# Propagation rounds over a second, shorter list of edges, a bitonic sort that swaps in place, and dense passes as loops, in a four-layer graph network

## The chip, the cores and the metric

One core of a Trainium2 chip runs the whole program. The metric is device time in microseconds (us): the median of three executions, 7498.3 (7497.25 to 7500.32). The profile comes from one further execution, which took 7505.7 us.

The engines are TensorE (PE), VectorE (DVE), ScalarE (ACT), GpSimd (POOL) and SyncE (SP). ACT and SP issue plain DMAs here; POOL issues indirect DMAs, which gather or scatter one row for each of the 128 partitions.

## What is computed

A graph of N = 100000 nodes with D = 32 features and E = 50000 edges, sorted by destination, passes four layers, each with a residual and a layer norm. The change touches work of the first and the third.

```python
edge_index = jnp.stack([src, dst])
x = _layernorm(x + _L0_gnn_ref(x, L0_gnn_beta, src, dst), axis=-1)
x = _layernorm(x + _L1_gnn_ref(x, L1_gnn_W1, ..., edge_index), axis=-1)
x = _layernorm(x + _L2_gnn_ref(x, edge_index), axis=-1)
x = _layernorm(x + _L3_gnn_ref(x, src, dst, edge_attr_3, edge_attr_10, edge_weight, 100000, ...), axis=-1)
```

The third layer propagates ten times over the edges. An edge brings the features of its destination (col) back to its source (row):

```python
deg = jnp.maximum(jax.ops.segment_sum(ones, row, num_segments=n), 1.0)
w = jax.lax.rsqrt(deg[row] * deg[col])
h = x
out = h
for _ in range(K):          # K = 10, BETA = 0.9, ALPHA = 0.1
    msg = w[:, None] * out[col]
    out = jax.ops.segment_sum(msg, row, num_segments=n)
    out = out * BETA + h * ALPHA
```

A node without outgoing edges keeps ALPHA * h after the first step. So only edges whose destination has an outgoing edge need a new value in later steps, and of these only those whose source has an incoming edge are read again.

## The kernel before

The edges lie as 128 partitions x J = 392 columns (EP = 50176 slots). An edge-wise pass runs over 14 chunks of C = 28 columns; a node-wise ("dense") pass over 25 chunks of 4096 nodes (37 with the edges' own rows). Sums over the edges of a node are scans along the partition's columns, followed by a carry from partition to partition: PE transposes the last column (`carries_pe`), DVE scans the 128 values, PE transposes them back, and DVE adds the carry chunk by chunk (the correction).

Stages follow each other with a barrier between; each has its own semaphores. Those that the change and the prediction touch:

- **Stage 1** (from line 601). POOL gathers x for both ends of every edge, 784 indirect DMAs (line 292). Meanwhile DVE makes the dense pass of x (`dense_dve`, line 221), sorts the edges by source, joins the sorted sources to the destinations by a merge and its way back (lines 752 to 754: a copy and two masked copies per step), and then takes dot products chunk by chunk as the gathers land (lines 846 and 847). The sort is bitonic over 65536 keys with values: K and V are 128 x 512 each, held twice, and `compare` (lines 697 to 703) writes from one copy to the other with seven instructions over 256 columns. Its 136 steps are written out; for strides above a partition, 14 PE transposes turn the tiles.
- **Stages 5 to 7** make the second layer: edge MLP with batch norm, in which DVE takes values out of PSUM and their statistics (lines 1188 and 1139), and the row finish (`finish_rows`, line 367), which corrects, normalises and stores rows with an extra column; its first two chunks are written out and the other twelve are a loop.
- **Stage 8** (from line 1252). SP stores X2, waits for a tile of zeros, sets UL and half of G to zero (line 1258, 8 DMAs each) and then stages the column indices for POOL (line 266), all on one queue. POOL gathers T2 rows, 392 indirect DMAs (line 273), and DVE scales and scans them. When the last has landed, the carry goes from partition to partition, DVE makes flags and places, corrects 14 chunks (lines 1348 and 1349), ACT puts rows together for U and SP stores them and the sums in G. DVE then builds the list of core edges (those that are read again): in each partition they move to the front by distances of 1, 2, 4 ... 256 columns, nine steps of four index instructions and four masked copies (lines 1369 to 1374). Their number per partition gives nb, the number of chunk pairs.
- **Stage 10** (lines 1432 to 1552). The list is worked in chunks of CB = 14 columns. A first pass fetches U rows (values and the place in the list from which the next value comes); then seven rounds follow (KSTEPS - 3). In a round DVE adds the carry to each chunk (lines 1524 and 1525), SP stores it to UL, POOL fetches 14 columns per chunk from UL by index tiles that SP stages ahead (two slots), DVE multiplies, adds and scans. A round can't start to fetch before all chunks are stored. At the end 14 columns per chunk are added to G by indirect DMAs that accumulate (line 1450).
- **Stage 11** gathers G for all edges (392 indirect DMAs, line 292), with a dense pass of T2 on DVE beside it (37 chunks), and the final stage begins with a dense pass of 25 chunks of the third layer's result (lines 231 to 240).

The core edges of these inputs are 7658, at most 83 in a partition; nb is 3, so the list has 6 chunks, 84 columns.

## Time and profile before

| | |
|---|---|
| median of 3 executions | 7498.3 us (7497.25 to 7500.32) |
| the profiled execution | 7505.7 us, span 7503.8 us |
| busy: PE, DVE, ACT, POOL | 990.8 (13%), 3999.5 (53%), 306.3 (4%), 4997.2 (67%) us |
| DMA moved | 281.45 MB, mean 38 GB/s |
| stage 1: gathers, dense pass, sort, join, dots | 34 to 1131 us |
| stage 8 with its tail | 2721 to 3362 us |
| stage 10 | 3362 to 4649 us |
| stage 11 | 4649 to 5212 us |
| final stage | 5780 to 7504 us |

The shares of busy time are averages over stages that are bound by different engines, and an engine that waits in one stage may set the end of another. What an edit is worth is read from the stage in which it lies: which wait ends last there, and what the other engines have to spare. In a timeline row the first number is the start, the second the length, and the brackets hold the idle time before it and what ended it.

### The profile page before, as it was taken

To read this page: it belongs to the slowest core of one execution; us is meant where nothing else is said; L and a number is where in the kernel's file an instruction comes from. 1 tells how busy PE (TensorE), PEld (TensorE's weight loads), DVE (VectorE), ACT (ScalarE), POOL (GpSimd) and SP (SyncE) were. 2 spreads that over 40 slices of the span, in tenths; PEclk is the share of its full clock that TensorE was granted. 3 is DMA by queue.
4 is the path that set the end of the run, shared out by engine and by line. 5 is a ranking of instruction groups with operands and counts; after the bars stand their busy time and mean duration, and the time that the engine had idled before them with its cause. 6 is when DMAs were issued, how large, how long until landed. Compare 5 with 4: busy or idle time off the path is not lost. (4 is left out here: it accounts for less than half of the span.)

```text
span 7503.8 us, 19020 instructions
## 1 busy us (share of the span) xinstructions
PE 990.8 (13%) x2150; PEld 456.9 (6%) x2150; DVE 3999.5 (53%) x4651; ACT 306.3 (4%) x555; POOL 4997.2 (67%) x4689
## 2 busy tenths in 40 slices
PE   0000000000001100000000000000000055655553
PEld 0000000000000000000000000000000022222221
DVE  8988608432322921152222222952222889999996
ACT  0000001000000100000000000000000000011110
POOL 6777770577776037736656657786777767777774
PEclk9999999855555555555555555555555578877776
DMA  4100000122221030022332333631001400000000
GB/s 139 26 12 16 16 12 25 48 59 53 59 53 26 23 122 13 13 76 18 18 24 18 18 17 43 162 70 10 10 10 30 138 15 15 17 18 18 17 15 11
DMA packets 228328, 281.45 MB, mean 38 GB/s; under 512 B 102204, under 2 KB 186798, under 8 KB 227870
## 3 DMA queue, kind: packets, MB, share of 16 engines
q0 software_dynamic: 159104, 74.86, 11.1%
q10 hardware_dynamic: 35136, 130.31, 4.9%
q1 hardware_dynamic: 34014, 75.62, 2.6%
q14 instruction: 67, 0.55, 0.0%
q8 instruction: 7, 0.11, 0.0%
HBM read 140.74 MB, written 141.90 MB: 38 GB/s over the span
## 5 line engine op out<-in xcount | busy, mean ns | idle before, releaser
L1423 POOL DMA_INDIRECT slot<-UL,islot x588 | 597.9, 1017 | 396.4 <-DMA islot<-dstS 209.1
L273 POOL DMA_INDIRECT slot<-T,islot x392 | 412.5, 1052 | 434.5 <-DMA islot<-dstS 310.7
L989 POOL DMA_INDIRECT R<-T,srcS x392 | 405.5, 1035 | 365.0 <-SPq L976 245.9
L1770 PE MATMUL psw<-w2g,HT 128*128 128x512 f32 x784 | 487.2, 778 | 424.3 <-DVE R L1955 424.3
L1681 POOL DMA_INDIRECT out_rows<-slot,sidxD x392 | 415.5, 1060 | 180.8 <-issue 139.7
L1703 POOL DMA_INDIRECT R<-T,srcD x392 | 423.4, 1080 | 166.7 <-issue 155.8
L292 POOL DMA_INDIRECT R<-G,srcD x392 | 443.7, 1132 | 127.1 <-issue 119.1
L303 POOL DMA_INDIRECT T<-slot,islot x392 | 412.4, 1052 | 145.4 <-issue 123.2
L292 POOL DMA_INDIRECT R<-in_x,srcD x392 | 421.7, 1076 | 130.5 <-issue 119.1
L292 POOL DMA_INDIRECT R<-in_x,dstD x392 | 427.6, 1091 | 119.4 <-issue 119.4
L1703 POOL DMA_INDIRECT R<-T,dstD x392 | 413.8, 1056 | 120.5 <-issue 120.5
L989 POOL DMA_INDIRECT R<-T,dstS x392 | 399.0, 1018 | 119.4 <-issue 119.4
L1532 DVE TENSOR_TENSOR frep<-slot,tab 128x448 f32<-128x448 f32 x42 | 38.8, 924 | 711.3 <-DMA slot<-UL,islot 711.3
L1173 DVE STREAM_TRANSPOSE slot<-R 128x896 f32<-128x896 f32 x14 | 15.6, 1111 | 723.6 <-DMA R<-T,dstS 723.6
L1782 PE MATMUL psx<-w2g,HT 128*128 128x384 f32 x784 | 302.5, 529 | 338.2 <-ACT HT L1811 300.2
L1975 DVE TENSOR_REDUCE T<-R 128x192 f32<-128x3072 f32 x98 | 327.6, 3343 | 0.2
L1306 DVE TENSOR_TENSOR valid<-slot,degrow 128x28 f32 x14 | 2.9, 207 | 496.2 <-DMA slot<-T,islot 496.2
L338 PE MATMUL pst<-ident,vec 128*32 128x128 f32 x9 | 3.5, 393 | 1846.1 <-DVEq L1537 983.6
L1770 PEld LDWEIGHTS psw<-w2g,HT 128*128 128x128 f32 x784 | 191.7, 256 | 704.0 <-issue 670.5
L1980 DVE TENSOR_REDUCE T<-R 128x256 f32<-128x2048 f32 x98 | 223.1, 2277 | 0.2
L477 DVE TENSOR_TENSOR slot<-t_l,rstd_l 128x896 f32<-128x896 f32 x14 | 15.3, 1092 | 324.0 <-DMA T<-slot,islot 323.9
L1950 DVE TENSOR_TENSOR R<-psw,sds 128x1536 f32<-128x1536 f32 x98 | 171.5, 1750 | 21.6 <-PE psw L1770 19.5
(498 smaller groups left out, 4368.1 us busy)
## 6 DMA issues: line engine op xcount, KB each, us to landing
R<-T ACTq DMA_DIRECT2D x72, 528.0 KB, 3.7
T<-R ACTq DMA_DIRECT2D x60, 528.0 KB, 3.1
T<-R ACTq DMA_DIRECT2D x36, 512.0 KB, 3.8
T<-slot SPq DMA_DIRECT2D x28, 462.0 KB, 2.5
R<-in_x ACTq DMA_DIRECT2D x24, 512.0 KB, 3.2
R<-T ACTq DMA_DIRECT2D x24, 512.0 KB, 3.5
out_rows<-R ACTq DMA_DIRECT2D x24, 512.0 KB, 3.0
UL<-R SPq DMA_DIRECT2D x42, 224.0 KB, 1.9
```

Source lines behind the costliest of these rows:

```text
L273: pool.indirect_dma_start(slots[q][:, o:o + width], None, t, bass.IndirectOffsetOnAxis(ap=islots[q][:, n * C + j:n * C + j + 1], axis=0), ...
L292: pool.indirect_dma_start(into[:, j * width:(j + 1) * width], None, table, bass.IndirectOffsetOnAxis(ap=index[:, j:j + 1], axis=0), bounds ...
L303: pool.indirect_dma_start(table, bass.IndirectOffsetOnAxis(ap=islots[q][:, j:j + 1], axis=0), slots[q][:, j * width:(j + 1) * width], None ...
L989: pool.indirect_dma_start(into[c % 3][:, j * T1W:(j + 1) * T1W], None, T1, bass.IndirectOffsetOnAxis(ap=index[:, e:e + 1], axis=0), bounds ...
L1423: pool.indirect_dma_start(slots[q][:, j * width:(j + 1) * width], None, table, bass.IndirectOffsetOnAxis(ap=islots[q][:, j:j + 1], axis=0) ...
L1681: pool.indirect_dma_start(out, bass.IndirectOffsetOnAxis(ap=sidxD[:, c * C + j:c * C + j + 1], axis=0), slots[c % 2][:, o:o + D], None, bo ...
L1703: pool.indirect_dma_start(ring[b % RING][:, o:o + D], None, T3, bass.IndirectOffsetOnAxis(ap=index[:, b * C + j:b * C + j + 1], axis=0), b ...
L1770: full = nc.tensor.matmul(psw[:, g * 512:(g + 1) * 512], HT[q][:, t * P:(t + 1) * P], w2g[:, g * 896:g * 896 + 512], start=True, stop=True)
L1782: full = nc.tensor.matmul(psx[:, g * 512:g * 512 + 384], HT[q][:, t * P:(t + 1) * P], w2g[:, g * 896 + 512:(g + 1) * 896], start=True, sto ...
L1950: v.tensor_tensor(o[:, :, 0:n].rearrange("p j (g w u) -> p j g w u", w=8, u=u), w[:, :, 0:n].rearrange("p j (g w u) -> p j g w u", w=8, u= ...
L1975: ch.tick(v.tensor_reduce(T48[:, t * 192:(t + 1) * 192], pr1.rearrange("p (m u) -> p m u", u=16), AX, ALU.add))
L1980: ch.tick(v.tensor_reduce(T64[:, t * 256:(t + 1) * 256], pr2.rearrange("p (m u) -> p m u", u=8), AX, ALU.add))
```

## The change

- **A second list.** After one pass over the first list (now fetching G rows), its 6 chunks are added to G at once, and stored to a table V1 (33 words: value and next place). A second list is built from the first in the same way: core edges whose destination has an outgoing core edge. It is worked in chunks of CB2 = 7 columns: a pass that fetches V1, then six rounds (KSTEPS - 4) over UL, then a second accumulating scatter. The second list is built on DVE between the first two chunks of the first scatter and the others.
- **The first list is built earlier.** Stage 8 splits its loop of 7 chunk pairs (1, 1 and 5) and puts the list work between; flags that need the row of the destination come with T2 (one more column, the place), which is worked out in the batch-norm stage (`places` and `placed`). U, its rows on ACT and their stores are gone; the sums are stored to G chunk by chunk. V1 is set to zero by nine DMAs behind those of UL and G.
- **The sort** holds K and V side by side, once. `swap` compares, copies the lower halves of both aside and exchanges with two masked copies over 512 elements. Steps up to 512 elements are written out (45 swaps); the seven higher merges are one loop with 16 swaps each (112), always seven strides across partitions, with keys offset by group. Each transpose of both tiles goes through one PSUM tile.
- **Dense passes** of stages 1, 11 and the final one become loops over chunk pairs (`dense_turns`); that of T2 in the second layer stays written out.

```diff
 KSTEPS = 10
-UW = D + 1
 T1W = D + 1
-T2W = D + 1
+T2W = D + 2
+VW = D + 1
 CB = 14
+CB2 = 7
+CW2 = CB2 * D
+NCB2 = J // CB2
+LAND = 512
 CW = CB * D
 NCB = J // CB
 ALPHA, BETA = 0.1, 0.9
...
-    U = nc.dram_tensor("U", (EP + 1, UW), F32, kind="Internal").ap()
+    V1 = nc.dram_tensor("V1", (EP + 1, VW), F32, kind="Internal").ap()
...
+        def dense_turns(dve, ch, s, din, dout, tmp, small, turns, total_rows=N):
...
+            full = total_rows // NODES_CH
+            assert full % 2 == 0
+            chunk(0, 0, P, 0, True)
+            chunk(0, 1, P, 1, True)
+            dve.sem_inc(turns, 1)
+            with ch.loop(1, full // 2, 8) as i:
+                for q in range(2):
+                    chunk(i, q, P, i * 2 + q)
+            chunk(full // 2, 0, width(full, total_rows), full)
...
-                    dense_dve(dve, ch, ds_, din, dout, tmp, small, ALLK)
+                    dense_turns(dve, ch, ds_, din, dout, tmp, small, turns1)
...
+                    def swap(stride, looped=False):
+
+                        n = SORTW // 2 // stride
+                        both = KV.rearrange("p (h n t s) -> p h n t s", h=2, t=2, s=stride)
+                        kept = held[:, 0:SORTW].rearrange("p (h n s) -> p h n s", h=2, s=stride)
+                        flag = above[:, 0:SORTW // 2]
+                        flags = flag.rearrange("p (a n s) -> p a n s", a=1, s=stride).broadcast_to([P, 2, n, stride])
+                        ch.tick(v.tensor_tensor(flag.rearrange("p (n s) -> p n s", s=stride), both[:, 0, :, 0], both[:, 0, :, 1],
+                                                ALU.is_gt))
+                        ch.link(v.tensor_copy(kept, both[:, :, :, 0]))
+                        if looped:
+                            dve.sem_inc(turns1, 1)
+                        ch.link(v.copy_predicated(both[:, :, :, 0], flags, both[:, :, :, 1]))
+                        if looped:
+                            dve.sem_inc(turns1, 1)
+                        ch.link(v.copy_predicated(both[:, :, :, 1], flags, kept))
+
+                    def direct():
...
+                    with ch.loop(0, LOG - 9, 74) as i:
+                        ch.link(v.tensor_single_scalar(bits, place, 1, ALU.bitwise_and))
+                        ch.link(v.tensor_single_scalar(place, place, 1, ALU.logical_shift_right))
+                        direct()
+                        ch.link(v.tensor_scalar(offs, group[:, :], float(1 << 18), None, ALU.mult))
+                        ch.link(v.tensor_tensor(K, K, offs, ALU.add))
+                        transpose(i * 2 + 1)
+                        for b in range(6, -1, -1):
+                            swap(1 << b, True)
+                        transpose(i * 2 + 2)
+                        for b in range(8, -1, -1):
+                            swap(1 << b, True)
+                        ch.link(v.tensor_tensor(K, K, offs, ALU.subtract))
+                        ch.link(v.tensor_single_scalar(group[:, :], group[:, :], 1, ALU.logical_shift_right))
...
+                    def places():
+
+                        dve.wait_ge(emptied, NCH)
+                        ch.link(v.tensor_scalar(live, posd[:, :], float(EP), None, ALU.is_lt))
...
+                        dve.sem_inc(cs[0], 1)
+
+                    def placed():
+
+                        carries_dve(ch, cs, 4, 1, ATS, pst, psb, ccol[:, :], ALU.mult, ALU.max, 0.0)
+                        ch.link(v.scalar_tensor_tensor(e_, FS[:, :], ccol[:, :], e_, ALU.mult, ALU.max))
+                        ch.link(v.tensor_tensor(x_, x_, e_, ALU.max))
+                        ch.link(v.tensor_scalar(y_, x_, 0.0, None, ALU.is_gt))
+                        ch.tick(v.tensor_copy(pair[:, 0:2 * J:2], rho[:, :]))
...
+                        if c == PLACED:
+                            places()
+                        if c == PLACED + 2:
+                            placed()
...
+                    rows = V1[0:EP, :].rearrange("(p j) f -> p (j f)", p=P)
+                    for n in range(0, VW, 4):
+                        w = min(4, VW - n) * J
+                        sp.dma_start(rows[:, n * J:n * J + w], tab[:, 0:w]).then_inc(blanked, 16)
...
+                    def chunks(first, end):
+
+                        with ch.loop(first, end, 12) as i:
+                            for q in range(2):
+                                c = i * 2 + q
+                                k = i - first if first else i
+                                dve.wait_ge(got[q], k * (16 * C) + 16 * C * (first + 1))
+                                dve.sem_inc(loops, 1)
+                                row = rows3(slots[q][:, 0:C * T2W], T2W)
+                                v.tensor_copy(R1[:, bass.ds(c * C + IPS * J, C)], row[:, :, D + 1])
...
+                    chunks(0, 1)
+                    ch.link(v.tensor_scalar(mcol[:, :], g_[:, J - 1:J], -1.0, float(J), ALU.mult, ALU.add))
+                    dve.sem_inc(counted, 1)
...
+                    for b in range(4):
+                        distance(ch, b, masks[b])
+                        shift(ch, b, masks[b], (fields[0], fields[2], fields[3]))
+                    chunks(1, 2)
+                    for b in range(4, STEPS):
+                        distance(ch, b, masks[b])
+                        shift(ch, b, masks[b], (fields[0], fields[2], fields[3]))
+                    close_list(ch, fields, iseg, iback, spot(INSIDE))
+                    dve.wait_ge(topped, 1)
+                    count_pairs(ch, psk, 2 * CB, nbi)
+                    chunks(2, HALF)
+                    dve.sem_inc(cs[0], 1)
...
-            LOOPS = KSTEPS - 3
...
+            LOOPS = KSTEPS - 4
...
-                            fetch(pool, q, U, UW, limit)
...
+                            for j in range(CB):
+                                pool.indirect_dma_start(slots[q][:, j * D:(j + 1) * D], None, G,
+                                                        bass.IndirectOffsetOnAxis(ap=islots[q][:, j:j + 1], axis=0),
+                                                        bounds_check=limit, oob_is_err=False).then_inc(got[q], 16)
...
+                                                        slots[q][:, j * VW:j * VW + D], None, bounds_check=2 * EP,
...
+                    pool.wait_ge(listed, 1)
+                    nb2 = pool.value_load(nbi2[0:1, 0:1], min_val=2, max_val=NCB2 // 2)
+                    for q in range(2):
+                        pool.wait_ge(kept[q], nb * 16)
+                        pool.sem_inc(begun, 1)
+
+                    def fetch(q, table, width):
+
+                        for j in range(CB2):
+                            pool.indirect_dma_start(slots[q][:, LAND + j * width:LAND + (j + 1) * width], None, table,
+                                                    bass.IndirectOffsetOnAxis(ap=islots[q][:, C + j:C + j + 1], axis=0),
+                                                    bounds_check=limit, oob_is_err=False).then_inc(got2[q], 16)
...
+                            fetch(q, V1, VW)
+                    with pool.Fori(1, LOOPS + 1) as t:
+                        pool.wait_ge(stored, t * nb2 * 32)
+                        pool.sem_inc(begun, 1)
+                        with pool.Fori(0, nb2) as i:
+                            for q in range(2):
+                                pool.wait_ge(staged2[q], t * nb2 * 16 + i * 16 + 16)
+                                pool.sem_inc(begun, 1)
+                                fetch(q, UL, D)
...
+                            sp.dma_start(V1v[:, bass.ds(c * (CB * VW), CB * VW)], slots[q][:, 0:CB * VW]).then_inc(kept[q], 16)
...
+                    ch.link(v.scalar_tensor_tensor(core2, ipS[:, :], float(EP), core, ALU.is_lt, ALU.mult))
+                    ranks(ch, core2)
+                    before_in_segment(ch)
...
+                    def back(i, q, first=False):
+
+                        c = i * 2 + q
+                        row = rows3(slots[q][:, 0:CB * VW], VW)
+                        ch.link(v.tensor_tensor(rows3(m1), spread(at(FL1, c)), repeat(carry[:, :], CB), ALU.mult))
+                        if not first:
+                            dve.wait_ge(sent[q], i * (16 * CB))
+                            dve.sem_inc(loops, 1)
+                            dve.wait_ge(kept[q], i * 16)
+                            dve.sem_inc(loops, 1)
+                        v.tensor_tensor(row[:, :, 0:D], rows3(c2(RL, c, D)), rows3(m1), ALU.add)
+                        v.tensor_copy(row[:, :, D], at(CP2, c))
+                        v.tensor_copy(islots[q][:, 0:CB], at(IBACK, c).bitcast(I32)).then_inc(filled, 1)
+                        dve.wait_ge(filled, c + 1)
+
+                    back(0, 0, True)
+                    back(0, 1, True)
+
+                    chb = Chain(dve, step10b)
+                    after_in_segment(chb, core2)
+                    dve.sem_inc(ca[0], 1)
+                    carries_dve(chb, ca, 2, 1, ABS, pst, psb, ccol[:, :], ALU.mult, ALU.max, 0.0, backward=True)
...
+                    for b in range(STEPS):
+                        distance(chb, b, masks[b])
+                        shift(chb, b, masks[b], fields2)
+                    close_list(chb, fields2, iplace, iback2, inside2)
...
+                    dve.sem_inc(listed, 1)
+                    with ch.loop(1, nb, 2) as i:
+                        back(i, 0)
+                        back(i, 1)
...
+                    with ch.loop(1, LOOPS + 1, nb2 * (2 + 2 * 6) + 4, nested=True) as t:
...
-                    dense_dve(dve, ch, ds_, din, dout, dtmp, small, ALLK2, NE)
+                    dense_turns(dve, ch, ds_, din, dout, dtmp, small, turns, NE)
...
-                    dense_dve(dve, ch, ds_, din, dout, dtmp, small, ALLK)
+                    dense_turns(dve, ch, ds_, din, dout, dtmp, small, loops)
```

## Rows read from the trace of the kernel before

**Rows 1.** Table by stretch (us, busy per engine): stage 8, rounds, stage 11.

```profile
2721.00:3262.00 541.00, 0.00 (x0) 0.00 (x0) 79.18 (x94) 0.00 (x0) 412.54 (x392) 0.50 0.10 13
3484.00:4479.00 995.00, 7.16 (x21) 4.18 (x21) 223.55 (x412) 0.00 (x0) 597.92 (x588) 0.50 0.32 20
4649.00:5212.00 563.00, 0.00 (x0) 0.00 (x0) 322.40 (x301) 11.88 (x37) 443.71 (x392) 0.50 0.44 92
```

**Rows 2.** Waits: engine, tile, line, releaser: total us, times, longest.

```profile
DVE prod L846 <- DMA R<-in_x,dstD: 211.8, 4, 67.6
```

**Rows 3.** Two source lines: min/median/max ns, first and last start.

```profile
L1423 POOL DMA_INDIRECT slot<-UL,islot x588: 994/1000/1667, 3500.6 to 4466.1; - x196
...
L1450 POOL DMA_INDIRECT G<-slot,islot x84: 1554/1554/1747, 4484.9 to 4639.5; - x84
```

**Rows 4.** DVE's groups by line, 3262 to 3362 (busy us, mean ns, idle).

```profile
L1374 DVE COPY_PREDICATED tab<-R,tab 128x391 f32<-128x391 int32 (+8 forms) x36 | 16.0, 523 | 0.0
...
L1349 DVE TENSOR_TENSOR R<-R,frep 128x896 f32<-128x896 f32 x14 | 15.3, 1092 | 0.5
```

**Rows 5.** Timeline (start us, us) at stage 8's end and stage 10's start.

```profile
3266.45 0.40 PE L338 MATMUL pst<-ident,R 128*32 128x128 f32 x1 [748.75 <-DVEq L1315]
...
3362.00 0.99 POOL L1423 DMA_INDIRECT slot<-U,islot  x1 [103.83 <-DMA islot<-srcS]
```

**Rows 6.** Timeline of the first of the seven rounds.

```profile
3484.10 0.40 PE L338 MATMUL pst<-ident,vec 128*32 128x128 f32 x1 [122.97 <-DVEq L1515]
...
3500.60 0.99 POOL L1423 DMA_INDIRECT slot<-UL,islot  x1 [27.85 <-DMA islot<-dstS]
3501.90 1.00 POOL L1423 DMA_INDIRECT slot<-UL,islot  x1 [0.30 <-issue]
...
3621.84 0.93 DVE L1532 TENSOR_TENSOR frep<-slot,tab 128x448 f32<-128x448 f32 x1 [17.96 <-DMA slot<-UL,islot]
...
3626.85 0.39 PE L338 MATMUL pst<-ident,vec 128*32 128x128 f32 x1 [141.11 <-DVEq L1537]
```

**Rows 7.** Timeline from the last round to stage 11.

```profile
4479.32 0.39 PE L338 MATMUL pst<-ident,vec 128*32 128x128 f32 x1 [138.14 <-DVEq L1537]
...
4484.92 1.75 POOL L1450 DMA_INDIRECT G<-slot,islot  x1 [17.85 <-DVE islot L1548]
...
4649.01 1.08 POOL L292 DMA_INDIRECT R<-G,srcD  x1 [7.95 <-POOLq L1427]
```

**Rows 8.** Timeline ahead of stage 8, SP's queue and POOL.

```profile
2673.82 0.33 SPq L1253 DMA_DIRECT2D X<-R  x1
...
2721.83 0.99 POOL L273 DMA_INDIRECT slot<-T,islot  x1 [310.74 <-DMA islot<-dstS]
```

**Rows 9.** Stage 1: groups by line, timeline, and the gathers' table by stretch.

```profile
L697 DVE TENSOR_TENSOR R<-R 128x256 f32<-128x256 f32 x136 | 57.8, 425 | 4.7
...
766.45 0.43 DVE L752 COPY jd<-R 128x512 f32<-128x512 f32 x1
766.92 1.29 DVE L753 COPY_PREDICATED R<-R 128x512 f32<-128x512 int32 x1
...
773.16 0.70 DVE L753 COPY_PREDICATED R<-R 128x512 f32<-128x512 int32 x1
...
215.00:680.00 465.00, 362.03 (x339) 1.00 0.07 13
766.00:808.00 42.00, 33.17 (x30) 1.00 0.07 12
```

**Rows 10.** Timeline of one line of finish_rows, unrolled and in its loop.

```profile
1200.40 1.09 DVE L408 TENSOR_TENSOR t_l<-t_l,R 128x896 f32<-128x896 f32 x1
...
1211.23 1.09 DVE L408 TENSOR_TENSOR t_l<-t_l,R 128x896 f32<-128x896 f32 x1
...
1245.62 1.09 DVE L408 TENSOR_TENSOR t_l<-t_l,R 128x896 f32<-128x896 f32 x1
```

**Rows 11.** The chain that ended last, at the final stage's dense pass.

```profile
5807.02 1.24 DVE R L234
```

More of the change, by code:

```diff
@@ L414, in chunk @@
                             dve.wait_ge(kept[q], i * 16)
-                        copy(nc, row[:, :, D], cols(extra, c))
+                        copy(nc, row[:, :, D:W], rows3(cols(extra, c, W - D), W - D))
                         dve.wait_ge(std_ready, c + 1)
@@ L706, in _ @@
-                    for k in range(1, LOG + 1):
-                        if k > 1:
-                            ch.link(nc.vector.tensor_scalar(bits[:, :], place[:, :], k - 1, 1,
-                                                            ALU.logical_shift_right, ALU.bitwise_and))
-                        ch.link(nc.vector.tensor_scalar(sign[:, :], bits[:, :], -2.0, 1.0, ALU.mult, ALU.add))
-                        ch.link(nc.vector.tensor_tensor(K[now[0]][:, :], K[now[0]][:, :], sign[:, :], ALU.mult))
-                        if k > 9:
-                            transpose()
-                            for b in range(k - 1, 8, -1):
-                                compare(1 << (b - 9))
-                            transpose()
-                        for b in range(min(k, 9) - 1, -1, -1):
-                            compare(1 << b)
@@ new lines, in direct, with transpose @@
+                    def direct():
+                        ch.link(v.tensor_scalar(sign, bits, -2.0, 1.0, ALU.mult, ALU.add))
+                        ch.link(v.tensor_tensor(K, K, sign, ALU.mult))
+                    def transpose(n):
+                        dve.sem_inc(turn, 1)
+                        dve.wait_ge(turned, n)
+                        ch.link(v.tensor_copy(KV, kvT[:, :]))
+                    for k in range(1, 10):
+                        if k > 1:
+                            ch.link(v.tensor_scalar(bits, place, k - 1, 1, ALU.logical_shift_right, ALU.bitwise_and))
+                        else:
+                            ch.link(v.tensor_single_scalar(bits, bits, 1, ALU.bitwise_and))
+                        direct()
+                        for b in range(k - 1, -1, -1):
+                            swap(1 << b)
@@ L1405, in build @@
[L1405 to L1409 removed]
+            psk = ps(ctx, "psk10", [1, P])
+            (taken, taken2, step10, fixed, stored, filled, filled2, at_ready, ar, loops, counted, topped, listed,
+             step10b) = (
+                sem(ctx, n + "10") for n in (
+                    "taken", "taken2_", "dve_", "fixed", "stored", "filled", "filled2_", "at_ready", "arep_ready", "loops",
+                    "counted", "topped", "listed", "list2_"))
@@ L1456, in _ @@
+                    for q in range(2):
+                        pool.wait_ge(sent2[q], nb2 * (16 * CB2))
                 @block.sync
@@ L1505, in _ @@
+                    dve.sem_inc(loops, 1)
+                    with ch.loop(0, nb, 2 * 5) as i:
                         for q in range(2):
@@ L1537, in _, with back2 @@
+                        ch.link(v.tensor_copy(last[:, :], s2[1][:, CB2 - 1:CW2:CB2]))
                         dve.sem_inc(cs[0], 1)
                         carries_dve(ch, cs, t, D, ATL, pst, psb, carry[:, :], ALU.mult, ALU.add, 0.0)
-                    def back(i, q, first=False):
+                    for q in range(2):
+                        dve.wait_ge(sent[q], nb * (16 * CB))
+                        dve.sem_inc(loops, 1)
+                    def back2(i, q, first=False):
                         c = i * 2 + q
-                        ch.link(v.tensor_tensor(rows3(m), spread(c2(FL, c)), repeat(carry[:, :], CB), ALU.mult))
+                        ch.link(v.tensor_tensor(rows3(m), spread(c3(FL2, c)), repeat(carry[:, :], CB2), ALU.mult))
```

540 lines of the change are left out of this document (303 added, 237 removed).

## The prediction, made before the changed kernel had run

> **What bounds the kernel now.** I read the table by stage first [rows 1], then the waits [rows 2], then the timeline where one stage gives way to the next. No engine bounds the whole: stage 8 keeps DVE busy for 79 of 541 us, the rounds for 224 of 995, and stage 11 for 322 of 563, while POOL issues one indirect DMA after another [rows 1]; a fetch takes 1.0 us, a scatter-add 1.55 [rows 3]. Stage 1 is POOL's too: DVE stands idle for 211.8 us in four waits for the last gathers of x [rows 2], and that is its slack there. So the time goes by the number of indirect DMAs and by the stretches in which DVE works while POOL stands still. Such a stretch is the 95.55 us from the first carry transpose (3266.45) to the first fetch (3362.00) [rows 4, 5].
>
> How many columns a list needs follows from the inputs. I counted on the graph: at most 83 first-list edges in a partition, so 6 chunks of 14 columns, which the 588 fetches (7 rounds of 84) bear out [rows 3]. Of the second list (first-list edges whose destination has an outgoing first-list edge; 3366 edges) there are at most 40, so 6 chunks of 7: 42 columns.
>
> **The change part by part.** The sum is made against the profiled execution, 7505.7 us (span 7503.8); the median of the runs shown, 7498.3, is 7.4 lower.
>
> *The end of stage 8.* List building, the place column and the U rows leave this stretch; the list goes under the T2 gathers, where DVE has 462 us to spare [rows 1]. The correction of 14 chunks stays: 28 instructions of 1.09 us are 30.6 [rows 4]. Carry, last store, block end and index landing I put at 9.4: a round goes from transpose to first fetch in 16.5, correction included [rows 6], so its other steps take some 7. 95.55 becomes 40: **-55.5**.
>
> *The rounds.* Before: from the first fetch (3362.00) [rows 5] to stage 11's first gather (4649.01) [rows 7] are 1287.0. After, in order:
> - one pass over the first list, the same 84 fetches, now of G: 122.1 (3362.00 to 3484.10). The preparation on DVE there (second-list ranks, 18 masked shifts of 0.52 us [rows 4]) is some 23 us and lies beside the first chunk's 14 fetches and landing, some 20.
> - transpose to first scatter-add: 5.6, as now at the end (4479.32 to 4484.92) [rows 7];
> - 84 scatter-adds: 156 (the starts of the first and the last, 4484.9 and 4639.5, are 83 steps of 1.86 apart) [rows 3]. The second list is built beside the first 28 of them (52 us; the list took 36 masked copies and 36 others of about 0.5 us, with its close about 50, so a stall of a few us at most) [rows 4]. V1's stores are issued well before the fetches;
> - the V1 pass, 42 fetches. A round now has 16.5 before its first fetch, 121.3 for 84 fetches with the last landing, and 5.0 from there to the next transpose [rows 6]. Half the fetches are 60.7, and with a last chunk of half size 64 to the transpose;
> - 6 rounds (one fewer) of 42. A fetch with its gap is 1.30, so 84 take 109.4 of the 121.3 and 11.9 are landing and changes of chunk. The correction shrinks to 13 in all before the first fetch, the last chunk to 3 or 4. If the rest halves too, a round is 13 + 60.7 + 3 = 76; if the 11.9 stay, 13 + 54.7 + 11.9 + 4 = 84. I take 81, nearer to the second, because chunks, waits and index loads stay at 6: 486;
> - 5.6, then 42 scatter-adds (78), then 8 from the last of them to stage 11's first gather, as now (its end 4641.1, the gather 4649.01) [rows 3, 7], and 2 for loop ends.
>
> That makes 927: **-360**; at 76 to 84 a round, -390 to -342.
>
> *V1 set to zero.* Nine more DMAs (6.6 MB) stand on SP's queue ahead of stage 8's first index load, which POOL waits for. X2's store and 16 such DMAs, 19.3 MB, keep POOL from 2673.82 to 2721.83 [rows 8]: 0.40 MB/us, so **+16.5** (the ends: 8 if it overlaps better, 20).
>
> *Places in the BN stage.* Some 18 instructions over 392 columns and one carry move into a stretch where DVE works without a break. At 0.52 us, the nearest row [rows 4], and a carry of 1.5: **+11**. The extra column in the row finish: +0.5. T2's rows grow from 33 to 34 words: nothing, as a fetch of 33 and one of 32 both take 1.0 [rows 3, 8].
>
> *Dense passes as loops.* Those of stages 1 and 11 lie under the gathers with 212 and 241 us of room [rows 1, 2]; without that cover each would cost what the third does. The third is on the chain that ended last, its chunks following each other at the pace of 1.24 us instructions [rows 11]. What a loop costs is seen in the row finish: unrolled chunks of 11 instructions follow at 10.83 us, the next three, in a loop, at 11.46 [rows 10]. That is 0.63 for 11; a dense chunk has 6. Between 0.35 and 0.63 times 22 chunks: 8 to 14, taken as **+10**. (The Trainium skill, Runtime: NRT & Kernel Launch, Instruction fetch mechanics, says that a taken branch out of the two pages held stalls while its target is loaded, and that kernels are better unrolled. 
> *The sort.* 136 compares of seven 0.42 us instructions [rows 9], about 2.8 us each, become 157 swaps: a compare (0.42), a copy (0.43) and two masked copies. The nearest rows are the same three instructions in the merge's way back: masked copies of 512 take 1.29 us at strides 1 and 2 and 0.70 to 0.73 beyond [rows 9]. 45 swaps have strides 1 or 2 (3.4 us), 112 longer ones (2.3): 411, and with 0.3 each for the loop (0.06 per instruction [rows 10]) and the unchanged rest about 590 against 465: DVE +125, with the looped dense pass +135, against a slack of 212. So no cost on DVE, but POOL gathers beside other work. A gather takes 362.03/339 = 1.07 us beside the sort, 33.17/30 = 1.11 beside masked copies [rows 9]; with DVE idle 1.00, as a fetch does [rows 3]. Some 240 gathers beside masked copies and copies and 90 that lose the quiet tail: 240 x 0.04 + 90 x 0.07 = 16; 30 gathers are few to go by, so I take **+25**, bounds 0 and +60. (The Trainium skill, SBUF — State Buffer, SBUF: two separate sides, lays such delays to copies in the fast two-port mode, which shut GpSimd out until they end; it is a rival below.)
>
> List work beside gathers and scatter-adds in stages 8 and 10, at the same few hundredths to a tenth of a us for some 70 DMAs: +5, bounds 0 and +12.
>
> Sum: -55.5 - 360 + 16.5 + 11 + 0.5 + 10 + 25 + 5 = **-347**. 7505.7 - 347 = 7158.7 profiled, 7.4 less for the median: **7151**.
>
> **Rivals.**
> 1. *All scales, POOL undisturbed.* Rounds of 76, nothing in stage 1 or for list work: 60 less, **7091**. For: fetches halve exactly. Against: per-chunk steps don't. 15%.
> 2. *Copies shut POOL out.* Each swap's copy of 0.43 us holds a gather up for its whole length: 157 x 0.43 = 67 in place of 25, **7193**. Against: 17 copies of 0.43 (7.3 us) lie in the stretch where 30 gathers took 33.17 us in all [rows 9], 3 more than 30 x 1.00, and the long ones began beside masked copies. 8%. This is the SBUF page's rule.
> 3. *Chunks of 7 are too short.* After a chunk has landed, DVE must multiply, SP load the next index list and POOL see it, while POOL fetches the other chunk for 7 x 1.30 = 9.1 us. If that chain took 12, each of 42 chunks would stall for 3: +126, **7277**. Against: from transpose to first fetch a correction, a store and an index landing together fit into 16.5 [rows 6]. 6%.
> 4. *Masked copies make the sort the bound, and slower than before.* The place is stage 1, the price that of a masked copy in the sort's patterns. At 1.29 for all 314 the sort takes about 700, +240: just past the slack, some 30 more than forecast, about 7180. To end over 7498 it must grow by 212 + 372 = 584 over 465, which takes (1049 - 298)/314 = 2.4 us per masked copy, almost twice the slowest row. 3%, at about **7520**.
> 5. *The second list is hardly shorter.* With 56 columns (more than 42 in some partition) rounds and passes grow by a third: 6 x 20 + 20 + 26, **7317**. My count says 40. 2%.
>
> **How the numbers follow.** Forecast 66%, rivals 15, 8, 6, 3 and 2%. The range, 7090 to 7235, holds the forecast with its bounds (rounds of 84: +18; stage 1 at +60: +35; V1 and list work: +11), rival 2, and most of rival 1. About 0.2%, 15 us, is what a measurement of this kernel tells from no change. Faster by more than that: all but rival 4, 0.96; within it 0.01; slower 0.03.
>
> **What would show it.** After the change: 84 fetches of G, 84 and 42 scatter-adds, 42 V1 fetches, 252 UL fetches; transposes of the rounds 81 us apart (76: rival 1; 99: rival 3); first fetch about 40 us after the T2 carry; the index wait ahead of stage 8 longer by 16; dense chunks of the final stage at 7.5 us; DVE still waiting for the last gathers in stage 1 by some 80 us, with gathers averaging 1.11. The prediction is wrong if that wait is gone, if POOL waits within a round for index loads, or if the second list's building holds the scatter-adds up by tens of us.

## The result, and the profile after

The changed kernel takes 7140.2 us (median of 8 executions, 7133.5 to 7144.1) against 7498.0 for the kernel before beside it: a ratio of 0.9523, 95% interval 0.9512 to 0.9533, so 358 us less. The forecast was 7151, range 7090 to 7235. The profiled execution has a span of 7152.8 against 7503.8, 351.0 less; the terms below add up to that. It ran 14 us over its median, the one before 8, so the terms read some 7 us slow.

The stages stand one behind the other, so the first and the last start of each line of indirect DMAs tell what each stage gained or lost. These are POOL's lines in the changed kernel: min/median/max ns, first and last start in us.

```profile
L329 POOL DMA_INDIRECT R<-in_x,dstD x392: 996/1000/2581, 36.1 to 1150.2; - x196
...
L310 POOL DMA_INDIRECT slot<-T,islot x392: 994/1000/2018, 2776.3 to 3315.9; - x196
...
L1553 POOL DMA_INDIRECT slot<-G,islot x84: 994/1000/1674, 3364.9 to 3476.9; - x84
...
L1561 POOL DMA_INDIRECT G<-slot,islot x84: 1554/1555/1900, 3492.8 to 3651.2; - x84
...
L1573 POOL DMA_INDIRECT slot<-UL,islot x252: 994/1000/1220, 3730.8 to 4181.9; - x126
L1573 POOL DMA_INDIRECT slot<-V,islot x42: 996/1000/1305, 3653.1 to 3707.1; - x42
...
L1598 POOL DMA_INDIRECT G<-slot,islot x42: 1554/1567/1772, 4197.8 to 4274.6; - x42
...
L329 POOL DMA_INDIRECT R<-G,srcD x392: 996/1000/2139, 4285.6 to 4854.8; - x196
```

The counts are those of the forecast: 84 fetches of G, 42 of V1, 252 of UL, 84 and 42 scatter-adds. Set against the same points before:

| stretch | before, us | after, us | difference | forecast |
|---|---|---|---|---|
| start to stage 5's first gather | 1368.2 | 1396.3 | +28.1 | +25 |
| from there to X2's store | 1305.6 | 1314.8 | +9.2 | +11.5 |
| X2's store to stage 8's first gather | 48.0 | 65.3 | +17.3 | +16.5 |
| stage 8's gathers, first to last start | 535.4 | 539.6 | +4.2 | +5, with stage 10's |
| last T2 gather to first fetch | 104.8 | 49.0 | -55.8 | -55.5 |
| first fetch to stage 11's first gather | 1287.0 | 920.7 | -366.3 | -360 |
| stage 11's gathers, first to last start | 561.8 | 569.2 | +7.4 | 0 |
| from there to the last scatter | 2278.7 | 2283.8 | +5.1 | +10 |

The first row varies from one execution to the next: in seven other profiles with the same first stage, stage 5's first gather starts at 1384.4 to 1395.1, which is 16 to 27 us later than before. The second list's building did not hold the scatter-adds up: the 84 take 158.4 us from first to last start, against 154.6 before.

A round in the timeline of the changed kernel (start us, us); it answers to [rows 6]:

```profile
3717.33 0.40 PE L375 MATMUL pst<-ident,vec 128*32 128x128 f32 x1 [174.12 <-DVEq L1770]
...
3730.77 1.00 POOL L1573 DMA_INDIRECT slot<-UL,islot  x1 [22.67 <-DMA islot<-srcS]
...
3784.82 1.00 POOL L1573 DMA_INDIRECT slot<-UL,islot  x1 [0.30 <-issue]
...
3791.59 0.56 DVE L1787 TENSOR_TENSOR frep<-slot,tab 128x224 f32<-128x224 f32 x1 [7.61 <-DMA slot<-UL,islot]
...
3795.42 0.40 PE L375 MATMUL pst<-ident,vec 128*32 128x128 f32 x1 [76.45 <-DVEq L1792]
```

13.4 to the first fetch, 55.1 for 42 fetches (to 3785.8), then **5.8 before the last landing is seen**, and 3.8 to the next transpose. The 5.8 are called the lag below: from the end of the last fetch to the instruction that uses what it brought. The six rounds average 79.4 (3717.33 to 4193.61, the last transpose). In the first round before, the last fetch is this row of the timeline, and the landing was seen at 3621.84 [rows 6]: there the lag was 8.6.

```profile
3612.23 1.00 POOL L1423 DMA_INDIRECT slot<-UL,islot  x1 [0.30 <-issue]
```

Three of the waits of the changed kernel (total us, times, longest):

```profile
POOL slot L310 <- DMA islot<-dstS: 337.1, 1, 337.1
...
DVE prod L894 <- DMA R<-in_x,dstD: 155.0, 3, 67.7
POOL slot L1573 <- DMA islot<-srcS: 140.0, 9, 23.4
```

DVE still waits for the last gathers of x, so stage 1 is still POOL's. POOL waits for index tiles at the starts of rounds, 6 times some 23 us; the other three waits of that row are 0.3. Within a round nothing stalls.

The sort, by groups of DVE between 224 and 765 us (busy us, mean ns | idle), and POOL's gathers beside it and beside stage 11's dense pass (by stretch: length, busy, count):

```profile
L736 DVE COPY_PREDICATED R<-R 128x512 f32<-128x512 int32 x157 | 138.1, 880 | 17.9 <-DVE R L733 0.2
L733 DVE COPY_PREDICATED R<-R 128x512 f32<-128x512 int32 x157 | 137.9, 878 | 18.9 <-DVE R L730 2.0
L730 DVE COPY R<-R 128x512 f32<-128x512 f32 x157 | 70.6, 450 | 0.0
L728 DVE TENSOR_TENSOR R<-R 128x256 int32<-128x256 f32 x157 | 66.8, 425 | 5.4
```

```profile
224.00:764.00 540.00, 425.15 (x378) 1.00 0.07 12
4337.00:4437.00 100.00, 78.98 (x70) 0.50 0.64 163
```

A masked copy averages 0.88 us, as the 1.29 and 0.70 of [rows 9] give for these strides. The four rows are 456 us with the idle time before them. From its first to its last instruction the sort takes 545 us (219.9 to 764.7) against 464 (215.1 to 679.5). A gather beside it takes 425.15/378 = 1.125 us here and 1.102 when the changed kernel was run again; beside the old sort 1.068 [rows 9].

A dense pass in its loop, three chunks on DVE:

```profile
4339.00 1.22 DVE L258 TENSOR_REDUCE R<-R 128x32 f32<-128x1024 f32 x1
...
4346.41 1.22 DVE L258 TENSOR_REDUCE R<-R 128x32 f32<-128x1024 f32 x1 [0.42 <-DVE R L267]
...
4353.44 1.22 DVE L258 TENSOR_REDUCE R<-R 128x32 f32<-128x1024 f32 x1
```

Two chunks take 7.41 and 7.03, and written out each takes 7.03 (before, from 4701.17 to 4708.20). So the loop costs 0.39 per pair, in the gap where it branches back.

### The profile page after: what moved, and what is told of

It is laid out like the page before. It is cut to its first block and busy times, and to the rows that moved or that the text cites. A ratio compares the mean times of both kernels' runs of the same rounds, so it can differ in the third digit from the quotient of the medians.

```text
span 7152.8 us, 19787 instructions
## 1 busy us (share of the span) xinstructions
PE 995.5 (14%) x2157; PEld 459.2 (6%) x2157; DVE 4046.9 (57%) x4496; ACT 291.1 (4%) x527; POOL 4813.0 (67%) x4437
## 5 line engine op out<-in xcount | busy, mean ns | idle before, releaser
L310 POOL DMA_INDIRECT slot<-T,islot x392 | 416.7, 1063 | 460.9 <-DMA islot<-dstS 337.1
L329 POOL DMA_INDIRECT R<-in_x,srcD x392 | 439.9, 1122 | 130.4 <-issue 119.1
L1573 POOL DMA_INDIRECT slot<-UL,islot x252 | 256.1, 1016 | 218.7 <-DMA islot<-srcS 140.0
L1787 DVE TENSOR_TENSOR frep<-slot,tab 128x224 f32<-128x224 f32 x36 | 20.1, 557 | 292.9 <-DMA slot<-UL,islot 292.9
```

The costliest lines, as they stand in the source:

```text
L310: pool.indirect_dma_start(slots[q][:, o:o + width], None, t, bass.IndirectOffsetOnAxis(ap=islots[q][:, n * C + j:n * C + j + 1], axis=0), ...
L329: pool.indirect_dma_start(into[:, j * width:(j + 1) * width], None, table, bass.IndirectOffsetOnAxis(ap=index[:, j:j + 1], axis=0), bounds ...
L1573: pool.indirect_dma_start(slots[q][:, LAND + j * width:LAND + (j + 1) * width], None, table, bass.IndirectOffsetOnAxis(ap=islots[q][:, C + ...
```

## The experiments

All give the time beside runs of the kernel before on the same chip. The kernel before takes 7493 to 7520 on these chips, so ratios are compared: the changed kernel has 0.9523 and, run again, 0.9519; 0.001 is 7.5 us. The intervals reach some 0.0015 (11 us) to each side, so differences below 20 us are read from the stages. In the profiles that share the first stage's code, its gathers (destinations, first to last start) spanned 1102 to 1114 us; a difference below that spread says nothing.

**The old sort in the changed kernel.**

```diff
-swap(1 << b) ... swap(1 << b, True)      # in place, partly a loop
+compare(1 << b)                          # seven instructions, written out, as before
```

(Shortened: the sort's transposes are those of before, too.)

> The changed kernel with the sort of before (136 compares of seven instructions, written out); all else as changed. Theory: beside the new sort a gather takes 425.15/378 = 1.125 us, beside the old one 362.03/339 = 1.068, and DVE ends earlier, so stage 1 ends some 24 of its 28 us earlier: about 7116. Rival: the gathers are late because of the dense pass as a loop and of DVE's longer work as such, and the form of the sort does not matter: 7140 within 6.

7138.6 against 7520.4: ratio 0.9492 (0.9477 to 0.9508), 22 us less than the changed kernel.

```profile
L329 POOL DMA_INDIRECT R<-in_x,dstD x392: 992/997/1952, 36.2 to 1120.6; - x196
```

The gathers span 1084 us, outside the others' 1102 to 1114. The theory holds in direction and about in size: the new sort costs some 20 us through POOL (18 to 30 by the spans), and gives nothing back, for DVE waits for the last gathers either way (204.7 us here, 155.0 with the new sort).

**Dense passes written out.**

```diff
-dense_turns(dve, ch, ds_, ..., turns)
+dense_dve(dve, ch, ds_, ..., ALLK)
```

> The changed kernel with the three dense passes written out again. Theory: the final stage gives 5 us back (1714.3 between its first gather and its last scatter against 1708.9 before), stage 11's gathers 7 (569.2 against 561.8) and stage 1's dense stretch 4: 7124. Rival: stage 11's 7 us have another source than the loop, since DVE has 217 us to spare there: 7131.

7142.5 against 7520.4: 0.9499 (0.9483 to 0.9515), 17 us less. Stage 11's gathers are the clean reading:

```profile
L329 POOL DMA_INDIRECT R<-G,srcD x392: 992/997/2142, 4273.5 to 4835.6; - x196
```

562.1 us, as before the change (561.8), against 569.2. So the loop, though DVE has over 200 us to spare there, costs 7 us through the gathers beside it: 1.133 us mean against 1.151. The final stage, first gather to last scatter, gives 4.7 back (1709.6 against 1714.3). How a loop on DVE slows the gathers stays open, and so does stage 1, whose span of 1098 lies 4 us below the others.

**V1's zeroing on ACT's queue.**

```diff
-sp.dma_start(rows[:, n * J:n * J + w], tab[:, 0:w]).then_inc(blanked, 16)
+act.dma_start(rows[:, n * J:n * J + w], tab[:, 0:w]).then_inc(blanked, 16)   # after blank, beside SP's
```

> The changed kernel with V1's nine zeroing DMAs issued from ACT's queue, not from SP's ahead of the index loads. Theory: a queue serves its DMAs in order, so the first index load of stage 8 lands 16 us earlier: 7124. Rival: the DMA engines are what is full, and V1's 6.6 MB on another queue hold up the other 19.3 MB by as much: 7140 within 6.

7157.6 against 7520.4: 0.9519 (0.9504 to 0.9535), no change: the rival. Its timeline:

```profile
2700.26 0.33 SPq L1402 DMA_DIRECT2D X<-R  x1
...
2704.65 11.16 ACTq L1421 DMA_DIRECT2D V<-R  x9
...
2765.61 0.99 POOL L310 DMA_INDIRECT slot<-T,islot  x1 [336.67 <-DMA islot<-dstS]
```

From X2's store to the first gather are 65.35 us, with one queue 65.3. 25.9 MB pass in that time, 0.40 MB/us with one queue as with two.

**X2's store and all zeroing on ACT's queue.**

```diff
-sp.dma_start(X2, R2[:, :]).then_inc(put, 16)      # and the 25 zeroing DMAs, then the index loads
+act.dma_start(X2, R2[:, :]).then_inc(put, 16)     # and the 25; SP has the index loads alone
```

> The changed kernel with X2's store and all 25 zeroing DMAs issued from ACT's queue; SP's has the index loads alone. Theory: the first gather of stage 8 starts some 60 us earlier, and the 25.9 MB move beside the gathers at little cost: 7080 to 7090. Rival: the index load shares the DMA engines with 25.9 MB and lands late all the same, and the gathers beside them are slowed: 7115 to 7140.

7113.9 against 7520.4: 0.9462 (0.9446 to 0.9477), 44 less; between the two.

```profile
2709.71 0.34 ACTq L1411 DMA_DIRECT2D X<-R  x1
...
2712.36 61.12 SPq L303 DMA_DIRECT2D islot<-dstS  x3
...
2728.66 0.99 POOL L310 DMA_INDIRECT slot<-T,islot  x1 [289.78 <-DMA islot<-dstS]
```

The index load was issued 2.7 us after X2's store and is seen only 16 us later, at the store's end (6.4 MB at 0.40 MB/us are 16). This is what the DMA engines moved for 8 us of that time, from 2717 to 2725, by queue (packets, MB, share of 16 engines; q1 is SP's queue, q10 ACT's):

```profile
q10 hardware_dynamic: 64, 3.21, 94.1%
q1 hardware_dynamic: 64, 0.01, 0.6%
```

Both queues move, as many packets each, but a packet of the store has 50 KB and takes 1.9 us (3.21 MB and 94.1% of 16 x 8 us, over 64), one of the index load 112 bytes. Each of the 16 engines has 8 of the load's packets to move and in these 8 us moved 4, between 4 of the store's. So the load was neither served alone nor put behind the whole store: it took turns with packets that are long. (The Trainium skill, DMA: Bandwidth & Descriptors, Issuing engines are not separate DMA queues, says that DMAs of all engines run on the same 16 DMA engines and interleave. The trace agrees: 64 packets of each queue in the same 8 us.) The load's first packets ran only 5.7 us after its issue; that part stays open.

**Copies doubled.**

```diff
 ch.link(v.tensor_copy(kept, both[:, :, :, 0]))
+ch.link(v.tensor_copy(kept, both[:, :, :, 0]))
```

(Here and in the next run the loop's count of instructions rises with it.)

> The changed kernel with each swap's copy of 512 elements made twice (157 more copies of 0.45 us, 71 us more on DVE, which has 155 to spare in stage 1). Theory (masked copies and two-input compares slow the gathers, fast copies hardly): the gathers of stage 1 span 1114 plus 5, within 8, as gathers of one program already differ by some 10. Rival (a copy in the fast two-port mode shuts GpSimd out for its whole length): 50 to 67 more.

7153.2 against 7493.0: 0.9546 (0.9530 to 0.9562), some 19 more.

**A masked copy doubled.**

```diff
 ch.link(v.copy_predicated(both[:, :, :, 1], flags, kept))
+ch.link(v.copy_predicated(both[:, :, :, 1], flags, kept))
```

> The changed kernel with each swap's second masked copy made twice (157 more of 0.88 us, 138 us and some waits more on DVE, just within the 155 it has to spare). Theory: about 105 more gathers run beside masked copies at some 0.15 to 0.2 us over 1.00: the gathers of stage 1 span 1114 plus 15 to 20. Rival (masked copies take only the shared read interface and do not hold up descriptors): no change, within 8. If DVE becomes the bound instead, its wait for the last gathers is gone.

7187.1 against 7493.0: 0.9591 (0.9575 to 0.9607), 52 more. The same line of POOL in the two, copies first:

```profile
L329 POOL DMA_INDIRECT R<-in_x,dstD x392: 992/1024/1953, 35.7 to 1155.8; - x196
```

```profile
L329 POOL DMA_INDIRECT R<-in_x,dstD x392: 992/1020/1956, 36.0 to 1190.1; - x196
```

The spans are 1120 and 1154, 6 to 18 and 40 to 52 over the others. A wait of 40.3 us for the last gathers remains on DVE in the second, so it is POOL that became slower. 157 more copies of 0.435 us, 68 in all, cost 6 to 19; 157 more masked copies of 0.88 cost 40 to 52, about 0.3 us each and more than twice what was expected. On copies the theory held (1120 against 1119 within 8), and its rival (50 to 67) falls. On masked copies both fall: the rival that they cost nothing, and the size that the theory gave them. Which gathers pay is to be seen in the same 540 us of the sort, in the changed kernel run again and with the masked copy doubled (length, POOL's busy time and count):

```profile
224.00:764.00 540.00, 423.30 (x384) 1.00 0.09 12
224.00:764.00 540.00, 430.57 (x360) 1.00 0.06 11
```

A gather beside the sort averages 1.102 us in the first and 1.196 in the second. In the timelines, gathers that begin while a masked copy runs average 1.14 us (201 of them) and 1.26 (326); those that begin while DVE stands idle take 1.00 in both. So the gathers beside masked copies pay; what holds them there is open.

**Unused places not fetched.**

```diff
-    bounds_check=limit                    # EP: the zero row is fetched
+    bounds_check=real                     # EP - 1, for G and UL
```

> The changed kernel with the bounds of the G and UL fetches one lower, so that index EP (the zero row, which unused list places and ends point to) is not fetched; these places keep what was in the slot and are multiplied by zero. In the first round of the changed kernel the last fetch ends at 3785.8 and its landing is seen at 3791.6, 5.8 us later, against 1.9 for the first chunk. Theory: the many rows that point to the same place pile up at one address; without them the lag falls to about 2, a round from 79.4 to 75.5, the whole by 25 to 30. Rival: the lag is the queue's own backlog of descriptors, or skipped rows cost the same: no change, within 6.

Chain ends, too, point to the zero row, and with a weight that is not zero; in this run they take what is left in the slot in its place. So the values that it returns are not those of the changed kernel; only its time is read. 7105.7 against 7493.0: 0.9482 (0.9466 to 0.9498), some 29 less. In the first round the last fetch ends at 3770.9 and its landing is seen at 3772.3:

```profile
3769.91 1.00 POOL L1574 DMA_INDIRECT slot<-UL,islot  x1 [0.31 <-issue]
...
3772.28 0.55 DVE L1788 TENSOR_TENSOR frep<-slot,tab 128x224 f32<-128x224 f32 x1 [5.82 <-DMA slot<-UL,islot]
```

The lag falls from 5.8 to 1.4, but fewer rows moved, so the cause is not yet told apart; the spread places below do that.

**Chunks of 14 for the second list.**

```diff
-CB2 = 7
+CB2 = 14
```

> The changed kernel with the second list in chunks of 14 columns: 2 pairs, so 4 chunks and 56 columns instead of 6 chunks and 42. Theory (time goes by columns; a change of chunk costs nothing now, POOL's gaps are 0.30 across chunks too): a round grows by 14 x 1.30 and 1 to 2 for the longer last chunk, 79.4 to 99; with the V1 pass and 14 more scatter-adds of 1.86 the whole by 160. Rival (the per-chunk steps that were put at 11.9 a round stay with the number of chunks, so 4 chunks save a third of them): a round of 94, the whole by 130.

7330.9 against 7493.0: 0.9784 (0.9767 to 0.9800), 197 more, beyond both. The first round in its timeline:

```profile
3733.14 0.39 PE L375 MATMUL pst<-ident,vec 128*32 128x128 f32 x1 [197.98 <-DVEq L1770]
...
3834.61 0.40 PE L375 MATMUL pst<-ident,vec 128*32 128x128 f32 x1 [99.83 <-DVEq L1792]
```

```profile
3818.57 1.00 POOL L1573 DMA_INDIRECT slot<-UL,islot  x1 [0.30 <-issue]
...
3829.60 0.92 DVE L1787 TENSOR_TENSOR frep<-slot,R 128x448 f32<-128x448 f32 x1 [18.07 <-DMA slot<-UL,islot]
```

101.5 us: 13.1 to the first fetch, 73.4 for 56 fetches, 10.0 of lag, 5.0 at the end; the six rounds average 102.9 (to 4350.46). Fewer chunks save nothing; time goes by columns, and the added columns, nearly all unused places, lengthen the lag from 5.8 to 10.0. Both expectations left that out, and with 3.9 more a round than the 99 of the theory, and as much in the V1 pass, it is most of the 37 that the theory missed.

**The changed kernel again, as a base for the next three.**

> The changed kernel as it is, as the base for the three beside it, since differences of some 0.3% are to be read and chips differ by as much. Every theory: the ratio found before, 0.952; the gathers of stage 1 span 1104 to 1114, as they did in the five profiles with the same first stage.

7147.6 against 7506.8: 0.9519 (0.9506 to 0.9532). The destination gathers span 1103.9.

**X2's store and the zeroing after the first index loads.**

```diff
+for q in range(2):
+    act.wait_ge(staged[q], 16)
 act.dma_start(X2, R2[:, :]).then_inc(put, 16)
```

(Set against the run with the store and all zeroing on ACT's queue, whose move is in this run, too.)

> The changed kernel with X2's store and the 25 zeroing DMAs on ACT's queue and only after the first two index loads of stage 8 have landed. Theory (what was issued first has the DMA engines first, whatever its queue): the first index load lands in 2 us instead of 16 as with ACT's queue alone, so another 14 are gained: 62 less than the changed kernel. Rival: later index loads, now beside 25.9 MB, make POOL wait as long in the third chunk: 45 less, or nothing gained over ACT's queue alone.

7087.4 against 7147.6 for the changed kernel on this chip, 60.2 less; to before 0.9442 (0.9429 to 0.9454).

```profile
2708.24 82.16 SPq L303 DMA_DIRECT2D islot<-dstS  x4
2710.84 1.38 POOL L310 DMA_INDIRECT slot<-T,islot  x1 [275.95 <-DMA islot<-dstS]
2710.85 0.34 ACTq L1413 DMA_DIRECT2D X<-R  x1
```

2.6 us from issue to use, and no later index load holds POOL up: the T2 gathers span 541.1 against 539.8. The size that the theory gave holds, 60.2 for 62. Its reason, that what was issued first has the DMA engines first, does not: the T2 gathers, issued behind the store and the zeroing, land within 8.0 us at most, while the store takes 18.3 and the zeroing DMAs up to 27.4.

```profile
DMA to landing us min/median/max: 2.3/2.5/8.0
...
X<-R ACTq DMA_DIRECT2D x1, 6272.0 KB, 18.3
```

The first line is that of the T2 gathers (L310). With nothing large under way, the first index loads had no long packets to take turns with. Whether a store in smaller packets would serve as well was not tried.

**Spread places.**

```diff
-ch.tick(v.tensor_scalar(index[:, :], t_, float(EP), None, ALU.add))
+ch.tick(v.tensor_scalar(index[:, :], t_, own0[:, :], None, ALU.add))   # own0 = 392 * p + 200
```

(One of several such lines; the chain ends and the V1 pass are changed likewise.)

> The changed kernel with every place and end that pointed to the one zero row EP pointing to a zero row of its own partition (row 200 of 392, never used by the lists), in the G, V1 and UL fetches; nothing is left out. Theory (the lag at a round's end comes from many rows read at one address): the lag falls from 5.8 to about 2, a round from 79.4 to 75.5, the whole by 28. Rival (skipping saved time because fewer rows moved, not because of one address): no change, within 6.

7107.0 against 7147.6, 40.6 less; to before 0.9467 (0.9454 to 0.9480).

```profile
3764.69 1.00 POOL L1575 DMA_INDIRECT slot<-UL,islot  x1 [0.30 <-issue]
...
3767.42 0.56 DVE L1791 TENSOR_TENSOR frep<-slot,tab 128x224 f32<-128x224 f32 x1 [5.86 <-DMA slot<-UL,islot]
```

Every row is fetched as in the changed kernel, and the lag is 1.7 us instead of 5.8. A round takes 74.1 (3697.73 to 4142.27, six) against 79.4; the run without these fetches has 74.2. So it is the many rows read at one address that cost the lag, not the rows as such. The gain is over the 28 expected, because the passes over G and V1 had the lag as well (the G pass to its scatter-adds: 10.9 us against 16.9).

**The old sort, the written-out dense passes, the late zeroing and the spread places together.**

> The changed kernel with the sort and the written-out dense passes of before, X2's store and the zeroing on ACT's queue after the first index loads, and the spread places. Theory: the parts add up, 24 for the sort, 12 for the dense passes, 62 for the zeroing, 28 for the places: 126 less than the changed kernel, ratio to before 0.935. Rival (the parts share slack): 80 to 100 less.

7008.8 against 7147.6, 138.8 less; to before 0.9335 (0.9322 to 0.9348), 498 us below the kernel before and the fastest version here. By stage, against the changed kernel on this chip: the gathers of stage 1 span 1076.3 against 1103.9 (-27.6), last gather of stage 5 to stage 8's first 279.1 against 338.4 (-59.3), stage 10 883.1 against 926.2 (-43.1), stage 11's gathers 562.2 against 568.6 (-6.4), the final stage 1709.6 against 1712.9 (-3.3). The parts add up, since each lies in a stage of its own; the 126 expected were short by what the spread places gave over their 28.

## Why the prediction was right, point by point

- *The second list* carries the gain, and by the mechanism forecast: -366 against -360. The counts of columns were exact. The number of indirect DMAs alone is some 304 of it: 294 fetches fewer at 1.30 us, 42 scatter-adds more at 1.86. The rest is one round fewer, with its steps around the fetches, and shorter corrections and lags. No run takes the second list out by itself; that 14 more columns cost 197 us bears the price of columns out.
- *A round*: 79.4 against 81. The sum was near, one of its parts was not. The prediction split off 11.9 us as "landing and changes of chunk", of which it kept most because "chunks, waits and index loads stay at 6". A change of chunk costs nothing, POOL's gap is 0.30 there too. Of the 11.9, 8.6 were a lag; it fell to 5.8, so the nearness of 81 is partly luck. In the changed kernel the spread places show the lag to come from rows at one address. For the kernel before this is argued: its 84 columns hold 60 edges of the list in an average partition (7658/128), so 24 places are unused, with 42 columns 16 (3366/128 = 26 used), with 56 columns 30, and the lags are 8.6, 5.8 and 10.0.
- *The end of stage 8*: -55.8 against -55.5; list building vanished under the gathers, whose span grew by 4.2.
- *V1's zeroing*: +17.3 against +16.5, at the rate taken from [rows 8]. The step named SP's queue as what holds the index load. In the changed kernel it stands there, but the bytes decide: with V1's nine DMAs on ACT's queue the 25.9 MB share the DMA engines and the load lands as late.
- *Places*: +9.2 against +11.5 with the extra column; no run tries this by itself.
- *Stage 1*: +28.1 against +25, 16 to 27 in the other profiles, and the old sort gives some 20 of it back. The reason (gathers slower beside masked copies) held, and the closeness of 28.1 is partly this one execution. DVE's part was wrong in two places. The sort takes 545 us, not 590, and the 590 is an error of adding: the step's own terms, 411 for the swaps, 34 to 47 for the loop and 84 for what the 136 compares of 2.8 leave of 465, make 529 to 542. And the forecast of the wait, some 80, left out that POOL's own delay lengthens it: 211.8, less the 85.3 by which the sort ends later, plus the 29.0 by which the gathers do, is 155.5, as measured (155.0).
- *Dense passes as loops*: +5.4 (1708.9 to 1714.3) in the final stage against +10. The step took the rise per instruction from the row finish [rows 10], 0.63 per chunk there; a dense chunk rises by 0.39 per pair. The row finish's loop addresses tiles by a register and the dense loop does not; that this makes the difference was not tried. And "hidden" was wrong in stage 11: DVE's cover of over 200 us was there, yet the gathers beside the loop lost 7.4 us, which the written-out pass gave back (562.1).
- *Rivals.* Chunks too short for the staging chain: no wait within a round is over 0.3 us. The second list no shorter: 42 columns. Masked copies at 2.4 us: 0.88. All scaling: 79.4, not 76. Copies that shut POOL out for their length: the stage's +28.1 lies far from the +67 of that rival, and 68 us more of copies cost 6 to 19. (The rival was drawn from the Trainium skill, SBUF — State Buffer, SBUF: two separate sides: GpSimd is locked out of the shared ports while a copy in the two-port mode runs. A loss of the whole length of each copy is not what was measured, and masked copies, which that section does not name, cost more.)

## What to carry to other kernels

Where a stage is a row of indirect DMAs, count them: fewer columns is time, and other work only shows by how it slows or delays them. Work that is hidden on an engine with time to spare can still cost through the gathers beside it, so a rewrite of hidden work should be tried against leaving it alone. Issue the small DMA that an engine waits for before the large ones: on another queue it takes turns with their packets, and beside packets of 50 KB it took 16 us, against 2.6 with none under way. Let unused indices point to many rows rather than to one.

## What the runs showed of the hardware that was not expected

- Rows fetched at one address: with many of a round's indices on one row, the last landing came 5.8 us (42 columns) and 10.0 us (56 columns) after the last fetch ended; with one row per partition 1.7 us.
- Two queues took turns packet by packet: 64 packets of 112 bytes beside 64 of 50 KB in 8 us. So an index load alone on its queue was in use 16 us after its issue beside a store of 6.4 MB that ACT had issued 2.7 us earlier, and after 2.6 us when it went first; gathers issued behind that store and the zeroing landed within 8.0 us.
- 157 more masked copies of 0.88 us on DVE lengthened a stage of 784 gathers by 40 to 52 us, 157 more copies of 0.435 us by 6 to 19. Gathers that began beside a masked copy averaged 1.14 us, and 1.26 with the masked copy doubled, against 1.00 beside an idle DVE.
- Profiles of the same first stage differ by up to 12 us in the span of its gathers (1102 to 1114).
